# An attention and feed-forward block on eight cores: both W1 products ahead of both W2 products, biases from memory, sums of k on TensorE

### Which function is being tuned?

```python
q, k, v = (x @ W.T + b, split into 16 heads of 16)
q = exp(q - max(q, over the head)); k = exp(k - max(k, over the head))
kv = einsum('bhsd,bhse->bhde', k, v)
y = einsum('bhqd,bhde->bhqe', q, kv) / (einsum('bhqd,bhd->bhq', q, k.sum(tokens)) + 1e-6)
x = layernorm(x + y @ Wo.T + bo)
h = relu(x @ quantize(W1).T + b1)               # 256 -> 1024; weights become -1, 0 or 1
x = layernorm(x + h @ quantize(W2).T + b2)      # 1024 -> 256
```

### Which lines change?

- The q and k bias and the bo and b2 rows are stored 128 times over in memory and loaded as full tiles on the queue of the other loads; the broadcast of the first by a TensorE product and a ScalarE copy is gone.
- The sum of k over tokens is four TensorE products per batch with a matrix of ones, where GpSimd added three times and TensorE multiplied once.
- The feed-forward order is: W1 of batch 0, W1 of batch 1, W2 of batch 0, W2 of batch 1.
- Even chunks go through ScalarE (high part and full value) and GpSimd (low part). Odd chunks go through VectorE alone, from PSUM: max(z, -b1) and its low part, where relu(z + b1) = max(z, -b1) + b1. The b1 left out is brought in through W2 by eight products, into the b2 row.
- The number of opening products without use is 8 instead of 5.

```diff
-WARM_UP = 5
+WARM_UP = 8
...
-        bqk_row = sb("bqk_row", [1, 2 * D])
...
+        b1_neg = sb("b1_neg", [P, NF])
+        b1_hi = sb("b1_hi", [P, NF // 2, P], F32R)
+        b1_lo = sb("b1_lo", [P, NF // 2, P], F32R)
...
-        k_tok = sb("k_tok", [P, D])
         qk_sum = sb("qk_sum", [P, NJ, D])
-        h_full = sb("h_full", [P, NH, S])
+        h_full = qk_pre
...
+        def chunks_before(b, f):
+
+            return NF // 2 * b + f // 2
...
             for c in range(ND):
                 load(lead_sb[:, c, :], lead[:, c, :], s_lead[c])
+            load(bqk_rows[:, :], bqk, s_w["bqk"])
             load(xt_rest[:, :, :], x_rest, s_xt_rest)
             load(xt_second[:, :, :], x_second, s_xt_second)
             load(w1[:, 0, :], w1_t[:, 0, :], s_w["w1_0"])
             load(xs[0][:, :, :], x[0].rearrange("(p j) c -> p j c", j=NJ), s_x[0])
             load(w1[:, 1, :], w1_t[:, 1, :], s_w["w1_1"])
+            load(const_cols[:, :], consts, s_w["consts"])
             load(wvo[:, :, :, :], wvo_t, s_w["wvo"])
+            load(bo_b2_rows[:, :, :], bo_b2, s_w["bo_b2"])
             for half in range(2):
                 rows = slice(half * NF // 2, (half + 1) * NF // 2)
                 load(w2[:, rows, :], w2_t[:, rows, :], s_w[f"w2_{half}"])
...
             def k_total(b):
 
-                pe.wait_ge(k_tok_ready, (NJ - 1) * (b + 1))
-                mm(ps[:, KV[b], 0:D], ones[:, :], k_tok[:, :], True, True).then_inc(ksum_done, 1)
+                for j in range(NJ):
+                    pe.wait_ge(exp_done, NJ * b + max(j, 1) + 1)
+                    last = mm(ps[:, KV[b], 0:D], ones[:, :], qk_exp[b][:, j, D:2 * D], j == 0, j == NJ - 1)
+                last.then_inc(ksum_done, 1)
...
                             if n >= NH:
-                                pe.wait_ge(h_ready, n - NH + 1)
+                                freed = hlo_ready[1] if unbiased(f) else h_ready
+                                pe.wait_ge(freed, chunks_before(*divmod(n - NH, NF)) + 1)
...
+            def b1_through_w2():
+
+                pe.wait_ge(b1_set, 3)
+                pe.wait_ge(w_quant, 4)
+                pe.wait_ge(x1lo_ready, ND)
+                for i in range(NF // 2):
+                    for part in (b1_hi, b1_lo):
+                        last = mm(ps[:, B1W2, 0:D], part[:, i, :], w2q[:, 2 * i + 1, :],
+                                  i == 0 and part is b1_hi, i == NF // 2 - 1 and part is b1_lo)
+                last.then_inc(b1w2_done, 1)
+
+            def ffn2(b, j):
                 if b == 0:
-                    pe.wait_ge(w_quant, 4)
-                    pe.wait_ge(x1lo_ready, j + 1)
+                    if j == 0:
+                        pe.wait_ge(b2_ready, 1)
+                    pe.wait_ge(x1lo_ready, ND * NB)
                 else:
                     pe.wait_ge(r2_done, j + 1)
-                for f in chunks:
+                for f in range(NF):
                     if j == 0:
-
-                        pe.wait_ge(hlo_ready[low_by_pool(b, f)], up_to(low_by_pool, low_by_pool(b, f), b, f, NF))
+                        pe.wait_ge(hlo_ready[unbiased(f)], chunks_before(b, f) + 1)
                     for part in (h_hi, h_lo):
                         last = mm(ps[:, F2[j], 0:D], part[b][:, f, j * P:(j + 1) * P], w2q[:, f, :],
                                   f == 0 and part is h_hi, f == NF - 1 and part is h_lo)
-                if chunks[-1] == NF - 1:
-                    last.then_inc(f2_done, 1)
+                last.then_inc(f2_done, 1)
...
-            pe.wait_ge(s_w["bqk"], 16)
-            mm(ps[:, BIAS, :], ones[0:1, :], bqk_row[:, :], True, True).then_inc(bias_done, 1)
...
             g_half(0, 1)
+            k_total(1)
             g_half(1, 0)
             kv_product(0)
-            k_total(1)
             g_half(1, 1)
             q_transpose(0)
             m_product(0)
             weight_total(1)
             kv_product(1)
-            o_product(0)
+            o_product(0, 0)
+            o_product(0, 1)
             q_transpose(1)
             m_product(1)
-            o_product(1)
+            o_product(1, 0)
             x1_transpose(0)
+            o_product(1, 1)
             ffn1(0, (0, 1))
-            for f in range(2, NF):
+            for f in range(2, NF - 2):
                 ffn1(0, (f,))
-            for chunks in (range(NF - 2), range(NF - 2, NF)):
-                ffn2(0, 0, chunks)
-                ffn2(0, 1, chunks)
             x1_transpose(1)
-            ffn2(0, 2)
+            for f in range(NF - 2, NF):
+                ffn1(0, (f,))
+            b1_through_w2()
             ffn1(1, (0, 1))
             for f in range(2, NF):
                 ffn1(1, (f,))
-            ffn2(0, NJ - 1)
-            for j in range(NJ):
-                ffn2(1, j)
+            for b in range(NB):
+                for j in range(NJ):
+                    ffn2(b, j)
...
-            act.dma_start(bqk_row[:, :], bqk).then_inc(s_w["bqk"], 16)
-            act.dma_start(const_cols[:, :], consts).then_inc(s_w["consts"], 16)
-            act.dma_start(bo_b2_rows[:, :, :].rearrange("p a d -> p (a d)"), bo_b2.to_broadcast([P, 2 * D])).then_inc(s_w["bo_b2"], 16)
...
                 n = NF * b + f
+                i = chunks_before(b, f)
                 act.wait_ge(f1_done, n + 1)
-                if n >= NH:
-
-                    bb, ff = divmod(n - NH, NF)
-                    act.wait_ge(hlo_ready[low_by_pool(bb, ff)], up_to(low_by_pool, low_by_pool(bb, ff), bb, ff, NF))
                 bank, bias = ps[:, F1[n % NH], :], b1_col[:, f:f + 1]
-                if not high_by_dve(b, f):
-                    nc.scalar.activation(h_hi[b][:, f, :], bank, ACT.Relu, bias=bias)
-                nc.scalar.activation(h_full[:, n % NH, :], bank, ACT.Relu, bias=bias).then_inc(h_ready, 1)
+                nc.scalar.activation(h_hi[b][:, f, :], bank, ACT.Relu, bias=bias)
+                if i >= NH:
+                    act.wait_ge(hlo_ready[0], i - NH + 1)
+                nc.scalar.activation(h_full[:, i % NH, :], bank, ACT.Relu, bias=bias).then_inc(h_ready, 1)
...
-            act.wait_ge(bias_done, 1)
-            nc.scalar.copy(bqk_rows[:, :], ps[:, BIAS, :]).then_inc(bias_ready, 1)
-            exp_tile(0, 0)
-            exp_tile(0, 1)
+            for j in range(NJ):
+                exp_tile(0, j)
             sums(0, 0)
-            exp_tile(0, 2)
-            exp_tile(0, 3)
+            exp_tile(1, 0)
+            k_sum_out(0)
+            exp_tile(1, 1)
             sums(0, 1)
-            exp_tile(1, 0)
-            exp_tile(1, 1)
-            k_sum_out(0)
             exp_tile(1, 2)
             sums(1, 0)
...
             w_round(1, 1)
+            w_clip(1, 1)
             normalise1(0)
-            w_clip(1, 1)
             x1_high(0)
-            for f in range(NF):
+            for f in range(0, NF // 2, 2):
                 hidden(0, f)
             normalise1(1)
+            hidden(0, NF // 2)
             x1_high(1)
-            for f in range(NF):
+            hidden(0, NF // 2 + 2)
+            for f in range(0, NF, 2):
                 hidden(1, f)
-                if f >= NF - NJ + 1:
-                    normalise2(0, f - (NF - NJ + 1))
-            for j in range(NJ - 1, NJ):
+            for j in range(NJ):
                 normalise2(0, j)
             for j in range(NJ - 1):
...
             def h_parts(b, f):
                 n = NF * b + f
-                dve.wait_ge(h_ready, n + 1)
-                if high_by_dve(b, f):
-                    nc.vector.tensor_copy(h_hi[b][:, f, :], h_full[:, n % NH, :]).then_inc(hhi_copied, 1)
-                if not low_by_pool(b, f):
-                    if high_by_dve(b, f):
-                        dve.wait_ge(hhi_copied, up_to(high_by_dve, 1, b, f, NF))
-                    nc.vector.tensor_tensor(h_lo[b][:, f, :], h_full[:, n % NH, :], h_hi[b][:, f, :].bitcast(F32),
-                                            ALU.subtract).then_inc(hlo_ready[0], 1)
+                i = chunks_before(b, f)
+                if i == 0:
+                    dve.wait_ge(b1_set, 1)
+                dve.wait_ge(f1_done, n + 1)
+                bank, low = ps[:, F1[n % NH], :], b1_neg[:, f:f + 1]
+                nc.vector.tensor_scalar(h_hi[b][:, f, :], bank, low, None, ALU.max).then_inc(hhi_kept, 1)
+                dve.wait_ge(hhi_kept, i + 1)
+                nc.vector.scalar_tensor_tensor(h_lo[b][:, f, :], bank, low, h_hi[b][:, f, :].bitcast(F32),
+                                               ALU.max, ALU.subtract).then_inc(hlo_ready[1], 1)
+
+            def b2_row():
+                dve.wait_ge(s_w["bo_b2"], 16)
+                dve.wait_ge(b1w2_done, 1)
+                nc.vector.tensor_tensor(bo_b2_rows[:, 1, :], ps[:, B1W2, 0:D], bo_b2_rows[:, 1, :], ALU.add).then_inc(b2_ready, 1)
...
-            dve.wait_ge(bias_ready, 1)
+            dve.wait_ge(s_w["bqk"], 16)
...
-            h_parts(0, 0)
+            statistics1(1, 1)
```

(169 more changed lines are left out.)

### What did one profiled run look like?

The page is one execution under the profiler, slowest core; times in us unless marked ns, Lnnn a source line. Parts: engine busy times, 40 slices in busy tenths (PEclk is TensorE's granted clock), DMA queues, the critical chain, the costliest instruction groups (busy, mean ns, idle before and its releaser), DMA issues.

```text
span 92.1 us, 1095 instructions; the slowest of 8 cores (89.3 to 92.1 us)
## 1 busy us (share of the span) xinstructions
PE 79.2 (86%) x368; PEld 60.5 (66%) x368; DVE 56.1 (61%) x114; ACT 47.1 (51%) x77; POOL 38.4 (42%) x54
## 2 busy tenths in 40 slices
PE   5899999997999999997979995299859999989900
PEld 5623444434789799876847883199758788979900
DVE  0000098875899917996773679920754469996460
ACT  0420005585809969988746996200120999705220
POOL 2000038979449286004171535800480355525530
PEclk9999999999999999999999999855699999999995
DMA  1987899999400960930007800000009600001531
GB/s 17 275 166 134 150 208 173 354 420 345 182 4 0 138 97 6 175 47 4 0 0 109 123 0 0 0 7 0 0 4 137 91 0 0 0 7 75 217 107 57
DMA packets 4712, 8.81 MB, mean 96 GB/s; under 512 B 353, under 2 KB 3041, under 8 KB 4706
## 3 DMA queue, kind: packets, MB, share of 16 engines
q1 hardware_dynamic: 2304, 6.29, 23.4%
q0 software_dynamic: 2112, 2.10, 15.7%
q10 hardware_dynamic: 290, 0.34, 2.6%
HBM read 5.59 MB, written 1.05 MB: 72 GB/s over the span
## 4 chain that ended last, share of the span: by engine, by line
PE 33%; DMA 16%; ACT 13%; issue 12%; POOL 11%; DVE 9%; SPq 2%; POOLq 1%; DVEq 0%; ACTq 0%
PE ps L234 29%; DMA w<-w_t 16%; ACT h_full L486 6%; POOL k_tok L729 5%; DVE h_lo L646 3%; ACT h_hi L485 3%; PE ps L318 2%; POOL h_lo L762 2%; POOL qk_pre L717 2%; DVE xs L629 2%; SPq L206 2%; PE ps L288 2%; ACT x_hi L473 1%; ACT w1q L428 1%; ACT q_t L461 1%
## 5 line engine op out<-in xcount | busy, mean ns | idle before, releaser
L234 PE MATMUL ps<-w2q,h_hi 128*128 128x256 f32 x64 | 17.9, 312 | 4.8 <-POOL h_lo L762 2.5
L234 PEld LDWEIGHTS ps<-w2q,h_hi 128*128 128x128 f32 x64 | 13.6, 212 | 5.9 <-POOL h_lo L762 2.9
L234 PE MATMUL ps<-w2q,h_lo 128*128 128x256 f32 x64 | 17.4, 304 | 0.0
L717 POOL TENSOR_TENSOR qk_pre<-qk_pre,qk_max 128x512 f32<-128x512 f32 x8 | 8.5, 1064 | 14.7 <-DVE qk_max L550 14.7
L646 DVE TENSOR_TENSOR h_lo<-h_full,h_hi 128x512 fp32r<-128x512 f32 x10 | 11.0, 1105 | 4.7 <-ACT h_full L486 4.5
L234 PEld LDWEIGHTS ps<-w2q,h_lo 128*128 128x128 f32 x64 | 13.6, 212 | 0.1
L545 DVE TENSOR_TENSOR qk_pre<-ps,bqk_rows 128x512 f32<-128x512 f32 x8 | 5.5, 688 | 12.6 <-PE ps L234 12.6
L762 POOL TENSOR_TENSOR h_lo<-h_full,h_hi 128x512 fp32r<-128x512 f32 x6 | 8.4, 1404 | 8.0 <-DVE h_hi L642 8.0
L486 ACT ACTIVATE h_full<-ps,const_cols 128x512 f32<-128x512 f32 x16 | 10.7, 718 | 0.9 <-POOL h_lo L762 0.9
L421 ACT ACTIVATE qk_exp<-qk_pre 128x512 f32<-128x512 f32 x8 | 4.9, 624 | 11.8 <-POOL qk_pre L717 11.7
L234 PE MATMUL ps<-x_hi,w1q 128*128 128x512 f32 x32 | 10.0, 401 | 0.7 <-ACT x_hi L473 0.7
(11 more groups left out here) (73 smaller groups left out, 138.0 us busy)
## 6 DMA issues: line engine op xcount, KB each, us to landing
w<-w_t SPq DMA_DIRECT2D x4, 512.0 KB, 14.7
xs<-bo_b_rows POOLq DMA_DIRECT2D x4, 512.0 KB, 5.5
xs<-x SPq DMA_DIRECT2D x2, 512.0 KB, 14.5
lead_sb<-lead SPq DMA_DIRECT2D x2, 384.0 KB, 4.8
xt_second<-x_second SPq DMA_DIRECT2D x1, 512.0 KB, 11.4
wvo<-wvo_t SPq DMA_DIRECT2D x1, 512.0 KB, 14.9
out<-xs SPq DMA_DIRECT2D x1, 512.0 KB, 2.8
out<-xs SPq DMA_DIRECT2D x4, 128.0 KB, 1.9
```

What stands on the lines that cost most here:

```text
L234: return nc.tensor.matmul(dst, lhs, rhs, start=start, stop=stop)
L717: nc.gpsimd.tensor_tensor(heads(qk_pre[:, j, :]), heads(qk_pre[:, j, :]), qk_max[:, j, :].unsqueeze(2).to_broadcast([P, 2 * HEADS, HD]), A ...
```

### How fast was the old version?

| | |
|---|---|
| time, median of 3 runs | 93.54 us (93.36 to 93.84) |
| the profiled execution's own time | 93.93 us |
| its span, slowest core (all cores) | 92.1 us (89.3 to 92.1) |
| mean granted clock, slowest core (all cores) | 0.951 (0.951 to 0.996) |
| TensorE busy | 79.2 us, 86% |
| VectorE, ScalarE, GpSimd busy | 56.1, 47.1, 38.4 us |
| VectorE, 128x512 fp32 from PSUM (L545) | 688 ns |
| ScalarE, 128x512 from PSUM with bias (L485, L486) | 717, 718 ns |

### What did the forecast say?

TensorE was to set the time from the first feed-forward product at 47.29 us. From 93.54 us, 5.2 came off in the feed-forward stage and 1.0 was added in the attention stage: 89.3 us, between 87.4 and 91.9.

### What happened to the run time?

Faster: a run takes 8.4% less time than it did.

The changed kernel takes 85.94 us, the median of four runs, where the kernel before took 93.69 us on the same chip: 0.916 of it, with a 95% interval of 0.910 to 0.922. Three of the runs took 85.78 to 86.06 us; the fourth took 90.40 us, with two of its eight cores at a mean granted clock of 0.89, and is left out of the ratio. The profiled executions went from 93.93 to 85.78 us and their spans from 92.1 to 84.0 us.

What follows compares the result with a forecast made beforehand.

Steps and rivals of the forecast that it cites:

- The length of the new stage: Feed-forward stage: TensorE runs nearly without gaps, 32.1 us of products plus about 1 us of waits, from 47.29 to 80.4 us.
- the term of 1 us: Opening of the feed-forward stage: about 1 us of TensorE waits added to the 32.1 us of products.
- where the old stage ended: End of the feed-forward stage before: taken as 85.57 us, against 80.4 after, so 5.2 us sooner.
- The attention stage: Ahead of the feed-forward stage: 2.7 us more products, less a 0.67 us wait and some 1 us at the loads; 1.0 us lost net.
- The cost of the sums of k over tokens on TensorE: Attention stage: eight fp32 products for two, six more of two 0.226 us matmuls each, 2.7 us; a 0.67 us GpSimd wait goes.
- less traffic beside the first loads: Start of the kernel: the first loads meet less traffic from the other queue, worth some 1 us.
- a clock that stays up once the gaps go: Feed-forward stage: TensorE nearly without gaps, with W2 matmuls counted at 0.12 us each, 15.4 us for 128.
- The rival, a clock that falls at a gap ahead of W2: Before W2: 128 matmuls at 0.23 us for 0.12 add 14 us, half of them 7, giving 96 us; chance of slower 0.06.

### Why the prediction had the direction right and the size too small

The prediction was 89.3 us, between 87.4 and 91.9, a gain of 4.2; the kernel took 85.94 us, a gain of 7.75 by the time and 8.1 by the span. The main cause is that TensorE no longer waits in the feed-forward stage and so keeps its clock: its idle time there fell from 4.6 to 4.9 us to nothing, and the time from the first W1 to the last W2 product from 40.2 to 32.1 us on the slowest core, from 39.0 to 32.1 on the median one. Two parts of the change bring this. With the new way of making the parts of h alone, in the old order, the stretch was 34.5 us, 4.5 less; with the new order alone, the parts made the old way, 36.05, 2.9 less. The two nearly add up: 7.4 us for the 6.9 of both, and each leaves a wait that the other takes away. The clock's fall was 1.4 us of the 6.9 on the median core, by the kernel before with filler products in its gaps, or 1.7 us, by the one core of the kernel before that kept its clock.

- The length of the new stage was forecast as 32.1 us of products and 1 us of waits. The whole stage took 32.1 us, 47.22 to 79.32: the first two chunks 2.0 us, the others 0.92 each. The waits did not come: the term of 1 us had no row behind it, and 0.0 us was measured. That is 1.0 us.
- The step that failed most was where the old stage ended. The prediction took 85.57 us, the end of the last TensorE stretch in the chain of waits, for the end of the last W2 product. That stretch ended with the third tile of batch 1; the chain then went on through that tile's sum and statistics, while TensorE worked on the fourth tile to 87.45 us. The new stage was summed to its very end and compared with an end one tile short: 1.9 us of gain left out.
- The attention stage was to lose 1.0 us net. It lost nothing: first W1 products at 47.09 us before and 47.07 after on the median core. The cost of the sums of k over tokens on TensorE was right in kind and size: 2.0 us in the forecast (2.7 less the wait of 0.67), 2.2 us measured when they alone were put back on GpSimd.
- What pays for these sums was put at 1 us, for less traffic beside the first loads. It was about 2 us, and most of it is something else. The kernel with the old loads, their bias product and five opening products starts W1 2.0 us later than one with the changed attention stage on the same chip. The first projections had run at half pace, 0.85 us per matmul for 0.43, behind a bias product of two matmuls of about 1 us each. With that product gone they start at 4.4 us for 5.4, and with eight opening products the pace is full after one to three of them. Read at the start of the projections of the first batch's third tile, the new loads give 1.3 to 1.9 us and the three more openings 0.3 to 0.8. The granted clock in the profile reads 1.00 there, so only the spacing of the matmuls tells.
- The forecast of a clock that stays up once the gaps go held: 1.00 from 47 us to the last product, on all eight cores. The rival, a clock that falls at a gap ahead of W2, had no gap to come from.

The three misses are 1.9, 1.0 and 1.0 us, together 3.9, and 4.2 + 3.9 is the 8.1 us of the spans. All three lay on the same side, so none hid another.

The new way of making the parts has one side that the forecast did not use. VectorE's low parts of h in the two traces (shortest, median and longest in ns, first and last start), before and after:

```profile
L646 DVE TENSOR_TENSOR h_lo<-h_full,h_hi x10: 678/954/1786, 50.5 to 80.5; 128x512 fp32r<-128x512 f32 x10
```

```profile
L649 DVE SCALAR_TENSOR_TENSOR h_lo<-ps,b_neg,h_hi x8: 750/751/752, 50.3 to 65.1; 128x512 fp32r<-128x512 f32 x8
```

With both inputs in SBUF an operation took up to 1.79 us; with one of them in PSUM none took more than 0.752. The Trainium skill, in "SBUF — State Buffer", section "Who interferes with whom", says that a VectorE instruction with two SBUF inputs contends with a GpSimd instruction that reads SBUF, through a shared read interface. The trace agrees: before, one of 1.22 us started at 52.20 and one of 1.64 us at 58.81, both while GpSimd made low parts, and after, 751 ns held while GpSimd was at the same work. How much of the 4.5 us of the new parts comes from this, and how much from fewer operations, no run separates. GpSimd's own low parts did not gain: their median was 1.30 us before and 1.87 after, for a reason that no run here shows, and TensorE did not wait for them.

### What carries over to other kernels?

When a new sum is set against an old end, take both from the same instruction: a stretch in the chain of waits ends where the chain leaves the engine, not where the engine's work ends. Where a product needs parts that slower engines make, both remedies pay, independent products in between and cheaper parts: here 2.9 and 4.5 us alone, 6.9 together. A wait that is left can cost more than its length: behind one of 2.5 us the clock fell to 0.51 for 3 us, behind waits of 0.6 and 1.3 us it held. Look at the spacing of the first matmuls for their pace, and at what stands ahead of the first real product. A small product there, waiting for its own load and run at the slow pace, cost 1.1 us, more than the 0.3 to 0.8 us that three more opening products gave.

### What did the runs show of the hardware?

- The pace at the start of the kernel before: 0.85 us per recorded 128x512 fp32 matmul up to 9 to 11 us, 0.43 after, with a granted clock of 1.00 in the record. With eight opening products and no bias product behind them the pace rose by 5 to 7 us. The Trainium skill, in "TensorE: Matmul & The Clock Gate", section "What's actually happening", says that the array starts at half rate and that activity releases it; the factor of two in the spacing agrees.
- Chips, and executions on one chip, differ in the clock that is granted to these kernels, which ran on four chips. On the first, in the profiled execution of the changed kernel, it was 1.00 up to the last product, and in another execution cores 2 and 3 alone had a mean of 0.89. On the second and the fourth it was 0.81 from some time between 12 and 16 us and back at 1.00 between 24 and 32 us, under unbroken TensorE work. On the third, two to eight cores had a mean of 0.82 to 0.84 in every run of the changed kernel; in the profiled one cores 6 and 7 were at 0.81 from 12 us to the end, and their feed-forward stretch took 36.4 us for 32.1. The same page of the Trainium skill, section "Seeing it yourself", tells of a peak-current limiter that takes a whole die to 13/16 of full clock, which is 0.81. The level agrees. The reach does not always: in one execution of the changed kernel cores 6 and 7 spanned 93.3 and 93.5 us at a mean of 0.83 and cores 4 and 5 of the same die 83.7 and 83.8 at 0.99, so the measurement decides that two cores of a die can be held alone.
